# The first layer of a bias network: one instruction per step against one per pair of steps, on rescaled tables

**Profile.** One profiled execution on the slowest core, in us unless ns is written; L12 is line 12 of the kernel. 1 busy time (PEld: TensorE's weight loads), 2 busy tenths in 40 slices (PEclk: granted clock), 3 DMA queues, 4 the chain that ended last, 5 costly groups with the idle time before them and its releaser, 6 DMA issues. The chain is left out here.

```text
span 1256.9 us, 23602 instructions
## 1 busy us (share of the span) xinstructions
PE 1130.3 (90%) x9576; PEld 495.5 (39%) x9576; DVE 1030.4 (82%) x1353; ACT 932.7 (74%) x1100; POOL 129.0 (10%) x93
## 2 busy tenths in 40 slices
PE   5359999999999999999999999998999799885792
PEld 2212223232332332332323323323888677763341
DVE  6779999999999999999999999995555589984322
ACT  3659999999999999999999999997555435442011
POOL 0010110110110101101101101000000110212005
PEclk9579999999999999999999999999999999996695
DMA  2161010110110110101101103000000100020224
GB/s 108 44 224 34 1 35 7 29 35 1 35 35 1 35 34 2 35 11 25 35 2 35 35 2 114 2 1 1 1 1 1 67 1 2 18 83 14 77 90 134
DMA packets 23307, 45.51 MB, mean 36 GB/s; under 512 B 5032, under 2 KB 10748, under 8 KB 22303
## 3 DMA queue, kind: packets, MB, share of 16 engines
q1 hardware_dynamic: 21664, 40.27, 10.6%
q0 software_dynamic: 1536, 3.72, 0.9%
HBM read 34.58 MB, written 9.87 MB: 35 GB/s over the span
## 5 line engine op out<-in xcount | busy, mean ns | idle before, releaser
L870 DVE SCALAR_TENSOR_TENSOR front_arena<-t_tm,cols_sb 128x1024 f32<-128x1024 f32 x512 | 640.9, 1297 | 9.4 <-PEq L798 8.9
L816 PE MATMUL ps<-front_arena,pbw_sb 64*64 64x512 f32 x4096 | 483.4, 601 | 14.6 <-DVE front_arena L879 10.8
L912 ACT ACTIVATE front_arena<-ps,cols_sb 128x1024 f32<-128x1024 f32 x384 | 421.2, 1121 | 39.7 <-PE ps L816 39.7
L816 PEld LDWEIGHTS ps<-front_arena,pbw_sb 64*64 64x64 f32 x4096 | 135.9, 132 | 355.7 <-ACT front_arena L912 222.3
L836 PE MATMUL ps<-front_arena,pbw_sb 128*32 128x512 f32 x2048 | 246.1, 598 | 0.0
L900 ACT ACTIVATE front_arena<-front_arena 128x1024 f32<-128x1024 f32 x224 | 237.8, 1062 | 7.9 <-DVE front_arena L870 7.9
L912 ACT ACTIVATE front_arena<-ps,pb_merged 128x1024 f32<-128x1024 f32 x128 | 145.0, 1133 | 0.0
L785 POOL TENSOR_SCALAR t_tm<-t_tm,negs 128x1024 f32<-128x1024 f32 x15 | 70.2, 4677 | 628.8 <-DMA t_tm<-log_offsets 628.7
L879 DVE TENSOR_SCALAR front_arena<-front_arena 128x1024 f32<-128x1024 f32 x160 | 110.2, 689 | 0.0
L836 PEld LDWEIGHTS ps<-front_arena,pbw_sb 128*32 128x32 f32 x2048 | 53.4, 109 | 128.6 <-issue 78.6
L823 PE MATMUL ps<-yp,alpha 64*64 64x512 bf16 x512 | 50.7, 376 | 0.0
(11 more groups left out here) (247 smaller groups left out, 1273.1 us busy)
## 6 DMA issues: line engine op xcount, KB each, us to landing
t_tm<-log_offsets SPq DMA_DIRECT2D x64, 256.0 KB, 4.5
x_cm<-in_x_cm SPq DMA_DIRECT2D x2, 1024.0 KB, 7.4
mlp_w_sb<-in_mlp_t SPq DMA_DIRECT2D x2, 1024.0 KB, 7.4
ew_a_sb<-in_ew_t SPq DMA_DIRECT2D x1, 2048.0 KB, 13.0
expert_in<-front_arena SPq DMA_DIRECT2D x4, 512.0 KB
mlp_w_sb<-in_ew_t SPq DMA_DIRECT2D x1, 2048.0 KB, 7.1
attn_tm<-in_expert_b SPq DMA_DIRECT2D x1, 2048.0 KB, 7.1
tail_arena<-expert_in SPq DMA_DIRECT2D x16, 128.0 KB
```

Of the source, the lines that this page charges most:

```text
L816: last = pe.matmul(ps[i * HID:(i + 1) * HID, bank(s) + j, :], w2[r], h1[r, i * IB:(i + 1) * IB], start=True, stop=not merged(s))
L870: nc.vector.scalar_tensor_tensor(z1[:, s % Z_RING], tab[b][0][:, f, :].unsqueeze(1).to_broadcast([P, W, W]), cols[:, C_W1:C_W1 + 1], tab[b ...
L912: nc.scalar.activation(h2[:, s % H2_RING].rearrange("p j n -> p (j n)"), ps[:, bank(s):bank(s) + 2, :].rearrange("p a n -> p (a n)"), ACT. ...
```

**Timings so far.**

| what | value |
|---|---|
| median of three runs | 1256.66 us (1255.86 to 1261.09) |
| the profiled execution | 1258.84 us, its span 1256.9 us |
| TensorE (PE) matmul busy | 1130.3 us, 90% |
| VectorE (DVE) busy | 1030.4 us, 82% |
| ScalarE (ACT) busy | 932.7 us, 74% |
| GpSimd (POOL) busy | 129.0 us, 10% |
| mean granted TensorE clock | 0.946 |

**Task.**

```python
pos = grid_q[:, :, None, :] - grid_kv[:, None, :, :]
bias = jnp.sign(pos) * jnp.log1p(jnp.abs(pos))
bias = jax.nn.relu(bias @ cpb_w1 + cpb_b1)      # first layer: x and y part, 64 wide
bias = jax.nn.relu(bias @ cpb_w2 + cpb_b2)      # second layer, 64 x 64
bias = (bias @ cpb_w3 + cpb_b3).reshape(b, GROUPS, H * W, Hd * Wd)
sim = jnp.einsum('bhid,bhjd->bhij', qh, kh) + bias
attn = jax.nn.softmax(sim, axis=-1)
```

**Patch.** The first layer is one instruction on VectorE for two steps (a "pair", 2048 elements a partition), with `tensor_tensor` in place of `scalar_tensor_tensor`. The factor w1x, which the old instruction applied to the x row, is multiplied into the x table beforehand: GpSimd rescales both tables of each coming pass, and VectorE does the first one ahead of the stage. The first relu, too, is one instruction per pair. Two pairs of the sixteen in a pass are merged (steps 14, 15, 30, 31) in place of every fourth step; of each eight pairs VectorE does three relus, ScalarE four, and one is merged. The small products' pieces are loaded by four transfers in place of two. ScalarE issues its first relu two pairs ahead (before: three steps), and the softmax's work stands at other steps; its output step on VectorE comes one pass later.

```diff
--- before.py
+++ after.py
@@ -64,8 +64,9 @@
 PE_TAPS = 6
 ACT_HATS = (1, 4, 6)
 LOW_AT = 32
-MERGE = 4
-NM = JF // MERGE
+PAIRS = JF // 2
+MERGE = 8
+NM = PAIRS // MERGE
 PIECES = ((0, 0), (0, 1), (1, 0), (0, 2), (2, 0), (1, 1))
 LEAD = 0
 Z_RING, SPLIT_RING, H2_RING = 8, 2, 8
@@ -122,7 +123,7 @@
         negs = sb("negs", [P, 2])
         pb2_merged = sb("pb2_merged", [P, 1])
         alpha = sb("alpha", [P, HID], BF16)
-        yp = sb("yp", [P, NB, NM, W], BF16)
+        yp = sb("yp", [P, NB, 2, NM, W], BF16)
         sel16 = sb("sel16", [LOW_AT + TB * NI, TB, P], BF16)
         max_row = sb("max_row", [LOW_AT + TB * NI, P], BF16)
         front_mem, mlp_mem = ExitStack(), ExitStack()
@@ -250,8 +251,9 @@
         def load_pieces(sp, row, b):
 
             for j in range(JS):
-                src = yp_dram[row * JG + JS + j].rearrange("r (u y) -> r u y", y=W)[:, 1:JU:2]
-                sp.dma_start(yp[j * HID:j * HID + len(PIECES), b], src).then_inc(yp_loaded[b], 16)
+                for w in range(2):
+                    src = yp_dram[row * JG + w * JS + j].rearrange("r (u y) -> r u y", y=W)[:, MERGE - 1:JU:MERGE]
+                    sp.dma_start(yp[j * HID:j * HID + len(PIECES), b, w], src).then_inc(yp_loaded[b], 16)
 
         with ExitStack() as front:
             def fsem(name):
@@ -618,6 +620,8 @@
                 nc.vector.tensor_copy(twice(0), sampled).then_inc(kv_ready, 1)
                 dve.wait_ge(act_kept, JS + 2)
                 nc.vector.tensor_tensor(u16(2), u_rest, u16(1), ALU.subtract).then_inc(kv_ready, 1)
+                dve.wait_ge(u_loaded[0], 16 * 2 * JS)
+                nc.vector.tensor_scalar(tab[0][0], tab[0][0], cols[:, C_W1:C_W1 + 1], None, ALU.mult)
                 dve.wait_ge(kv_done, 1)
                 for ct in range(CT):
                     for i in range(NI):
@@ -713,8 +717,8 @@
         STEPS = JF * NB
         TOTAL = G * STEPS
         GROUP = 4
-        AHEAD = 3
-        VECTOR_RELUS = (0, 2, 4, 8, 10)
+        AHEAD = 2
+        VECTOR_RELUS = (0, 2, 4)
         with ExitStack() as mid:
             def msem(name):
                 return mid.enter_context(nc.semaphore(name))
@@ -725,26 +729,25 @@
             tab_ready = msem("tab_ready")
             block = mid.enter_context(nc.Block())
 
-            AT_SCORES, AT_TURN, AT_MAX, AT_SHIFT, AT_AV = 1, 2, 3, 4, 6
-            ACT_KEEP, ACT_EXP = 4, 24
-            DVE_MAX, DVE_ROW, DVE_REST, DVE_LOW, DVE_OUT = 16, 20, 21, 24, 31
-
-            def merged(s):
-                return s % MERGE == MERGE - 1
-
-            def on_vector(s):
-                return s % 16 in VECTOR_RELUS
-
-            def on_scalar(s):
-                return not merged(s) and not on_vector(s)
+            AT_SCORES, AT_TURN, AT_MAX, AT_SHIFT, AT_AV = 1, 2, 3, 5, 7
+            ACT_KEEP, ACT_EXP = 4, 27
+            DVE_OUT, DVE_MAX, DVE_ROW, DVE_REST, DVE_LOW = 1, 8, 10, 11, 13
+
+            def merged(m):
+                return m % MERGE == MERGE - 1
+
+            def on_vector(m):
+                return m % MERGE in VECTOR_RELUS
+
+            def on_scalar(m):
+                return not merged(m) and not on_vector(m)
 
             def relus(kind, s):
 
                 return sum(kind(i) for i in range(s + 1))
 
-            def point(t):
-
-                return (t % 2) * JU + t // 2
+            def ring(m):
+                return z1[:, 2 * m % Z_RING:2 * m % Z_RING + 2]
 
             def bank(s):
 
@@ -764,7 +767,7 @@
                 for g in range(G - 1):
                     for b in range(NB):
 
-                        sp.wait_ge(z1_ready, g * STEPS + JF * (b + 1))
+                        sp.wait_ge(z1_ready, g * JF + PAIRS * (b + 1))
                         load_offsets(sp, g * 2 + (b + 2), b)
                         sp.wait_ge(z1_free, Z_RING + g * STEPS + JF * (b + 1))
                         load_pieces(sp, g * 2 + (b + 2), b)
@@ -781,9 +784,10 @@
             def _(pool):
                 def table(b):
 
-                    t = tab[b][1].rearrange("p f w -> p (f w)")
-                    nc.gpsimd.tensor_scalar(t, t, negs[:, 0:1], negs[:, 1:2],
-                                            ALU.mult, ALU.add).then_inc(tab_ready, 1)
+                    for co in range(2):
+                        t = tab[b][co].rearrange("p f w -> p (f w)")
+                        scale, bias = (negs[:, 0:1], negs[:, 1:2]) if co else (cols[:, C_W1:C_W1 + 1], 0.0)
+                        nc.gpsimd.tensor_scalar(t, t, scale, bias, ALU.mult, ALU.add).then_inc(tab_ready, 1)
 
                 nc.gpsimd.memset(zeros, 0.0).then_inc(zero_ready, 1)
                 for g in range(G):
@@ -802,24 +806,25 @@
 
                     if s >= 3:
                         pe.wait_ge(h2_ready, s - 2)
-                    if merged(s):
-                        pe.wait_ge(z1_ready, s + 1)
-                        pe.wait_ge(yp_loaded[s // JF % NB], (s // STEPS + 1) * 16 * JS)
-                    elif on_vector(s):
-                        pe.wait_ge(h1_ready_v, relus(on_vector, s))
+                    m, w = divmod(s, 2)
+                    if merged(m):
+                        pe.wait_ge(z1_ready, m + 1)
+                        pe.wait_ge(yp_loaded[s // JF % NB], (s // STEPS + 1) * 2 * 16 * JS)
+                    elif on_vector(m):
+                        pe.wait_ge(h1_ready_v, relus(on_vector, m))
                     else:
-                        pe.wait_ge(h1_ready_a, relus(on_scalar, s))
+                        pe.wait_ge(h1_ready_a, relus(on_scalar, m))
                     h1 = flat(z1[:, s % Z_RING])
                     for i in range(NI):
                         for j in range(JS):
                             r = slice(j * HID, (j + 1) * HID)
                             last = pe.matmul(ps[i * HID:(i + 1) * HID, bank(s) + j, :], w2[r],
-                                             h1[r, i * IB:(i + 1) * IB], start=True, stop=not merged(s))
-                    if merged(s):
+                                             h1[r, i * IB:(i + 1) * IB], start=True, stop=not merged(m))
+                    if merged(m):
                         for i in range(NI):
                             for j in range(JS):
                                 r = slice(j * HID, (j + 1) * HID)
-                                y = yp[r, s // JF % NB, s % JF // MERGE, i * (W // NI):(i + 1) * (W // NI)]
+                                y = yp[r, s // JF % NB, w, m % PAIRS // MERGE, i * (W // NI):(i + 1) * (W // NI)]
                                 last = pe.matmul(ps[i * HID:(i + 1) * HID, bank(s) + j, :], alpha[r],
                                                  y.unsqueeze(2).to_broadcast([HID, W // NI, W]),
                                                  start=False, stop=True)
@@ -863,55 +868,60 @@
             @block.vector
             def _(dve):
 
-                def first(s):
-
-                    b, f = s // JF % NB, point(s % JF)
-                    dve.wait_ge(z1_free, s + 1)
-                    nc.vector.scalar_tensor_tensor(
-                        z1[:, s % Z_RING], tab[b][0][:, f, :].unsqueeze(1).to_broadcast([P, W, W]),
-                        cols[:, C_W1:C_W1 + 1], tab[b][1][:, f, :].unsqueeze(2).to_broadcast([P, W, W]),
-                        ALU.mult, ALU.max if merged(s) else ALU.subtract).then_inc(z1_ready, 1)
-
-                def relu1(s):
-
-                    z = flat(z1[:, s % Z_RING])
-                    dve.wait_ge(z1_ready, s + 1)
+                def first(m):
+
+                    b, u = m // PAIRS % NB, m % PAIRS
+                    x, y = (t.rearrange("p (w u) n -> p w u n", w=2)[:, :, u] for t in tab[b])
+                    dve.wait_ge(z1_free, 2 * (m + 1))
+                    nc.vector.tensor_tensor(
+                        ring(m), x.unsqueeze(2).to_broadcast([P, 2, W, W]),
+                        y.unsqueeze(3).to_broadcast([P, 2, W, W]),
+                        ALU.max if merged(m) else ALU.subtract).then_inc(z1_ready, 1)
+
+                def relu1(m):
+
+                    z = ring(m).rearrange("p w y x -> p (w y x)")
+                    dve.wait_ge(z1_ready, m + 1)
                     nc.vector.tensor_scalar(z, z, 0.0, None, ALU.max).then_inc(h1_ready_v, 1)
 
-                AT = {DVE_MAX: "max", DVE_ROW: "row", DVE_REST: "rest", DVE_LOW: "low", DVE_OUT: "out"}
+                AT = {DVE_MAX: "max", DVE_ROW: "row", DVE_REST: "rest", DVE_LOW: "low"}
+                for m in range(TOTAL // 2):
+                    p, k = divmod(m, PAIRS)
+                    if k == 0 and p >= 1:
+                        dve.wait_ge(tab_ready, 2 * p)
+                    first(m)
+                    if m >= 1 and on_vector(m - 1):
+                        relu1(m - 1)
+                    if k in AT and p >= 1:
+                        soft_vector(dve, AT[k], p - 1)
+                    if k == DVE_OUT and p >= 2:
+                        soft_vector(dve, "out", p - 2)
```

(45 more changed lines are left out.)

**After the run.** Slower: a run takes 3.1% more time than it did.

The changed kernel took 1299.4 us (median; 1295.1 to 1300.6) against 1258.9 for the kernel before on the same chip: a ratio of 1.031, interval 1.0276 to 1.0343. The predicted 1246 was 53 us off, on the wrong side.

A forecast was written before the change was run, and what follows sets the result against it. The prediction took VectorE to set the pace; freed, ScalarE and TensorE meet at 765 to 770 us. With about 1% lost the stage takes some 777, 11 less, so the kernel 1246 us, range 1233 to 1260.

The forecast's parts named there:

- VectorE's own work: Bias stage: 2048-element first layers take off some 50 to 95 us, larger relus return at most 22; well under 750 us.
- the first layer of a pair: VectorE in the bias stage: one tensor_tensor of 2048 elements should take about 2.22 us, against twice 1.30.
- ScalarE's double relu: ScalarE in the bias stage: a relu of 2048 costs at most 1.90 us, adding at most 30 us to 750 busy.
- a guessed 0.08: ScalarE: each double relu spares some 0.08 us of a start, so about 20 us are added, giving 770.
- TensorE's work: Bias stage: TensorE loses 64 of 128 merged steps, so 14 to 26 us go: a floor of about 765.
- The stage of 777 us: Bias stage: ScalarE and TensorE meet at 765 to 770 and lose about 1%; some 777 us, 11 less.
- about 1%: Bias stage: the loss when two engines that near each other have three pairs of banks between them.
- VectorE was taken as what sets the pace: Bias stage before the change: VectorE sets the pace, as its first layer waited 0.5 us in all.
- the slack that the prediction gave it: Bias stage before the change: VectorE was counted busy for 762 of the 788 us.
- The opposite way that the prediction named: Bias stage: 1.9 us relus and four-pair ring make TensorE and ScalarE wait; stage 800, kernel 1268 us; slower 0.13.
- The ends of the stage: Start and end, outside the bias stage: should change by under 1 us.

**Why the prediction was wrong.**

**The main cause of the measured 3.1%: the order in which the change puts the longer instructions, on two engines at once.** ScalarE has the first relus of two neighbouring pairs (5 and 6 of each eight), 1.93 us each, close behind one another, and VectorE has its softmax operations at pairs at which TensorE hasn't yet made their input. With nothing but the places of both altered (ScalarE's relus on pairs 0, 2, 4, 6 and VectorE's on 1, 3, 5; five softmax operations of VectorE up to two pairs later) the kernel took 1250.1 us instead of 1299.4, and the bias stage 773.9 instead of 820.3. The places account for all of the loss and more.

**Each of these two cures alone does almost nothing.** With later softmax places alone the kernel took 1293.3 us; with alternate pairs alone 1302.7; with both 1250.1. In the changed kernel VectorE waited 92 us of 740 on the softmax, TensorE 44 us on ScalarE and ScalarE 47 us on TensorE. With the softmax places mended, the waits between TensorE and ScalarE stayed at 44 and 47 us and VectorE simply waited elsewhere (75 us for a free buffer). With the pairs mended, ScalarE's wait on TensorE fell to 2 us, but it waited 55 us for VectorE, which stood 79 us in the softmax. The reading that fits: two loops limited the stage at nearly the same pace (817.8 us with the softmax places mended, 827.4 with the pairs mended, 820.3 with neither), so that mending one showed the other.

**Right: the amounts.** The prediction said that VectorE's own work falls well under 750 us: it shows 173 of 200 us, about 710 of the stage's 820, and nearly all of the rest is waits. It priced the first layer of a pair at 2.22 us and got 2.29. It let ScalarE's double relu take at most 1.90 us up to the next instruction's start, less a guessed 0.08 for which no row stood; it took 1.80 and is 1.93 long. TensorE's work, forecast at about 765 us, is some 767 in the kernel with both places altered (an estimate: 198.2 of 200 us, over its stage of 773.9). The Trainium skill, in "VectorE: DVE Perf Modes", section on the TRN2 errata, gives an fp32 tensor_tensor of 2048 elements as (N + 151) / 0.96, 2291 ns; the trace agrees with 2291. The stage of 777 us that it summed up from these amounts was also right for a kernel that can use them: with both places altered the stage took 773.9 us.

**Wrong: the step from amounts to time.** The prediction let two engines that come near each other, with three pairs of banks between them, lose "about 1%", some 10 us on the 765 to 770 of their work; no row stood behind that figure. In the changed kernel the stage took 820.3 us, some 50 above that work and 6% above the 774 that the same instructions need in another order. In that other order the loss was as small as forecast: TensorE was busy 198.2 of 200 us. Three pairs of banks cover three steps; ScalarE's two first relus together with the two bank relus (the second relus, from PSUM) between them last 5.6 us, while TensorE needs 2.8 us for the second layer of three steps. The even share of busy time before, 95% and more on three engines, said nothing of whether the pieces come in an even order.

**Also wrong: VectorE was taken as what sets the pace, and as freed.** The prediction read this from a first layer that hardly ever waited (0.5 us). But the trace of the kernel before shows where VectorE stood still, 25 us of 740, about all of the slack that the prediction gave it (us in total, times, longest):

```profile
ACT front_arena L912 <- PE ps L816: 34.1, 60, 0.8
...
DVE soft L697 <- PE ps L667: 21.5, 14, 2.0
...
DVE small L677 <- PE ps L652: 3.7, 3, 2.0
PE ps L816 <- ACT front_arena L912: 2.0, 3, 0.9
```

VectorE and ScalarE waited for TensorE, which itself was busy 199.8 of 200 us. With VectorE freed, ScalarE's relus per step and as many merged steps as before, the stage took 783.1 us, only 5 less than the 788.3 before, and TensorE was busy 199.3 of 200: TensorE limited the stage already.

The prediction counted VectorE's work and not where in its queue that work stands. In the changed kernel VectorE stood up to 3.7 us at once in front of the output step, and the first layer behind it in the queue came only afterwards. Places of the softmax can cost time without any pair form: the kernel before with the change's softmax places on all three engines took 1277.8 us, some 18 more, with VectorE's waits on the softmax at 52 us in place of 25. ScalarE's waits on TensorE rose there too, from 34 to 52, so VectorE's share of the 18 us is not shown.

**The opposite way that the prediction named was right in its waits, and wrong in its reason and its price.** It said that TensorE and ScalarE would wait on each other with relus of 1.9 us and a ring of four pairs, a stage of 800 us and a kernel of 1268, and gave a slower kernel a chance of 0.13. They did wait on each other, and with VectorE's softmax waits mended the stage still took 817.8 us, so this loop alone is dearer than 800. But the same relus with the same ring took 773.9 us when both engines' places were altered: length and ring alone don't do it, the order does. The ring itself was not the trouble: VectorE waited 4 us for a free buffer in the changed kernel.

**The ends of the stage.** Forecast was under 1 us; measured were 4.5 us ahead and about 4 behind. Ahead, eight loads of the pieces are issued in 6.1 us where four took 3.1, and the first layer starts at 74.6 us against 72.7; the first relu then stands behind the first layers of two pairs instead of two steps, and the first bank relu comes 8.6 us after the start against 6.0. The 4 us behind the stage were not traced to a cause and may be scatter: from the start of the last bank relu to the end it was 394.0 us in the changed kernel and 388.3 in that with later softmax places, which has the same work there, against 389.9 before.

**What the other ways back were worth.** With ScalarE's relus cut again into steps, the kernel took 1284.4 us, 15 less, and with later softmax places besides 1273.7. The Trainium skill says in "Perfetto Trace Analysis", section "Optimizing Scalar/DVE Operations", that breaking up instructions may let work finish sooner where Scalar or Vector cause bubbles on other engines without being saturated. The trace agrees in direction: the bubbles went from 47 to 18 us on ScalarE and from 44 to 29 on TensorE. But here even spacing of the long relus, together with the later softmax places, brought more than cutting them (1250.1 against 1273.7 us). ScalarE's larger share of relus (four of eight pairs, where seven steps of sixteen before) matters less: with four merged pairs of sixteen in place of two the kernel took 1288.0 us, with ScalarE waiting 85 us for TensorE. Added to the cut relus and the later softmax places, the four merged pairs brought the kernel from 1273.7 to 1258.6 us, the time before the change.

**What stays open.** The alternate pairs also put each long relu at the start of a group of four steps, in front of its first bank relu, where in the change three of the four stood in the middle of a group. Whether the even distance or this place in the group does it was not tried apart. Nor was a deeper ring, or more pairs of banks, tried with the change's own order.

**What to carry to other kernels.**

When instructions are joined into longer ones, lay out one period of every engine's queue anew: spread the long ones evenly on the engine that also drains PSUM, and put an operation that waits for another engine where its input is surely made. Look at a lost gain by pairs of waits between engines: if A waits for B and B for A by like amounts, and neither is full, try another order before you cut the amount, as it was the order here. And if one cure changes the waits but not the time, try it with the next before it is dropped: here the two were worth 6 and -3 us alone, no more than the scatter, and 49 together.

**What the runs showed of the hardware that was not expected.**

GpSimd's rescale of a table (1024 elements) took 4.64 and 4.78 us in two passes of the kernel before, and 1.12 and 1.20 us for the two tables of a pass in the changed one, where it falls into VectorE's wait for the output step; with both places altered, where VectorE has no such wait, the first of the two takes 3.73 and 4.05. At the start of the stage it works the other way: VectorE's relu of a pair takes 2.07 us beside GpSimd and 1.22 without it.

```profile
79.01 2.07 DVE L885 TENSOR_SCALAR front_arena<-front_arena 128x2048 f32<-128x2048 f32 x1
81.00 4.47 DVE L876 TENSOR_TENSOR front_arena<-t_tm 128x2048 f32<-128x2048 f32 x2
85.39 2.06 DVE L885 TENSOR_SCALAR front_arena<-front_arena 128x2048 f32<-128x2048 f32 x1
87.38 4.47 DVE L876 TENSOR_TENSOR front_arena<-t_tm 128x2048 f32<-128x2048 f32 x2
91.77 1.22 DVE L885 TENSOR_SCALAR front_arena<-front_arena 128x2048 f32<-128x2048 f32 x1
```

```profile
75.45 4.54 POOL L790 TENSOR_SCALAR t_tm<-t_tm,cols_sb 128x1024 f32<-128x1024 f32 x1
79.99 6.38 POOL L790 TENSOR_SCALAR t_tm<-t_tm,negs 128x1024 f32<-128x1024 f32 x1
```

The first fence is VectorE, the second GpSimd, both of the changed kernel at the start of the stage. In "SBUF — State Buffer", section "Who interferes with whom", the Trainium skill has the two engines share a pair of ports under an exclusive lock; the rescale's four times longer run beside a busy VectorE agrees with that. With the later softmax places alone, a rescale that began 0.17 us ahead of a first layer kept its 1.12 us, and the first layer took 3.08 us in place of 2.29. GpSimd has 45 us to spare in each pass, so its own longer run costs nothing here.
